# A graph network with GRU cells on one core: the exit through a transposing transfer instead of TensorE transposes

## The chip, the cores and the metric

One core of one Trainium2 chip. The metric is the device time of the kernel in microseconds; smaller is better. All times are of one launch that computes all 64 graphs.

## The reference, cut to what matters

```python
# x (64, 128, 128), adj (64, 128, 128), nodemask (64, 128), weight (5, 128, 128)
h = jnp.maximum(_layernorm(x, axis=-1), 0.0)
A = (adj != 0).astype(x.dtype)
for l in range(5):
    m = jnp.einsum('bnd,de->bne', h, weight[l])
    agg = jnp.einsum('bij,bid->bjd', A, m)
    gi, gh = agg @ w_ih.T + b_ih, h @ w_hh.T + b_hh      # split into r, z, n
    r = sigmoid(i_r + h_r); z = sigmoid(i_z + h_z)
    n = tanh(i_n + r * h_n)
    h = (1.0 - z) * n + z * h
return x + h * nodemask[..., None]
```

## The kernel before

**Tiling.** Four graphs of 128 nodes make a group, so there are 16 groups (`G`). A group with one of its 5 layers is an item, and there are 80 items. The state `hT[g]` of a group is kept feature-major (128 features on the partitions, 4 x 128 nodes along the free side, f32). Beside it `hT_hl[g]` holds the same state as two f16 halves, high and low, because each product is made of three f16 matmuls (high x high, low x high, high x low; `product`, L249). The aggregation over edges needs the state node-major (`nat`), and it gets there through a transposing transfer of both halves (`turn_h`, L203 to L211). The first state goes the other way with `turn_h0`.

**Order.** `item_order` (L26) lists the 80 items. Two items of one group are at least 6 places apart. The sixteen last-layer items (`LEAVING`) have the places k = 54, 59, 60, 64, 65, 66, 69, 70, 71, 72, 74, 75, 76, 77, 78, 79. Each engine has its instructions written out in one loop over steps 0 to 83 (80 items and `TAIL` = 4), and runs them in that order. Only semaphores tie the engines together.

**One step s on each engine:**

- TensorE (PE): with `step - 3` in `LEAVING` first `output` (L295), four f32 transposes of 128x128 into the one PSUM bank `ps_x`; then `from_h(s)` (z, r, n products of the state: 9 matmuls of 512 columns, into `ps_z`, `ps_r`, `ps_hn`), `aggregate(s+1)` (8 matmuls of 128 columns), `from_agg(s)` (9 matmuls of 512 columns: r, n, z). `from_h(s)` waits in `ps_z` for `zdiff(s-3)`, in `ps_r` for the sigmoid of s-1 and in `ps_hn` for `rhn(s-1)`.
- ScalarE (ACT): `agg_high(s+1)` L337, `sigmoid_r(s)` L341, `h_high(s-2)` L361 (f16 high half of the new state; not for last-layer items), `sigmoid_z(s)` L347 in place in PSUM, `tanh(s)` L354.
- VectorE (DVE): `agg_low(s+1)` L450, `rhn(s)` L458, `pre_n(s)` L464, `zdiff(s-1)` L470; with `step - 3` in `LEAVING` then `result(s-3)` L479, four instructions of 128x128 that take the transposed state from `ps_x`, multiply by the mask and add `x_in`. Results therefore fall into steps 57; 62, 63; 67 to 69; 72 to 75; 77 to 82.
- GpSimd (POOL): `update(s-1)` L596 (h = n + z*(h-n)), `difference(s)` L590, `h_low(s-1)` L603 (f16 low half; not for last-layer items). These are tensor_tensor instructions with all operands in SBUF.
- SyncE (SP) issues loads, transposing transfers and stores from one list sorted by planned step: `turn_h` at `max(k + 3.4, nxt - 2.5)`, where nxt is the place of the group's next layer, `store(k)` at k + 5.0, loads 14 steps ahead.

**Around the exit.** `ps_x` has one holder at a time (`holders`, `take_x_bank`, L161 to L176): `output` of one item waits for `y_ready` of the item before it. All the four other DVE instructions of a step take one tensor from PSUM; `result` too takes `ps_x` from PSUM and `x_in` from SBUF. `h_lo_ready` counts kept items only, hence `KEPT_UP_TO`.

Of the kernel before, what the change touches and what calls it, by code (L numbers as in the profile page):

```python
# [40 lines left out]
def gnn_kernel(nc, x, adj, mask, weight_t, w_ih_t, w_hh_t, b_ih, b_hh, out):  # L41
# [8 lines left out]
    FIRST_AT = [AT[g, 0] for g in range(G)]  # L50
    assert FIRST_AT == sorted(FIRST_AT)
    LEAVING = [k for k, (g, l) in enumerate(ORDER) if l == L - 1]
    KEPT_UP_TO = [sum(l < L - 1 for _, l in ORDER[:k + 1]) for k in range(ITEMS)]

    x_g = x.rearrange("(g b) n d -> g n b d", b=GRAPHS)
    adj_g = adj.rearrange("(g b) i j -> g i b j", b=GRAPHS)
# [2 lines left out]
    with ExitStack() as ctx:  # L59
# [3 lines left out]
        def ring(name, n, shape, dt=F32):  # L63
            return [sb(f"{name}{i}", shape, dt) for i in range(n)]
# [7 lines left out]
        def sems(name, n):  # L72
            return [sem(f"{name}{i}") for i in range(n)]
# [12 lines left out]
        scale, unscale = sb("scale", [P, 1]), sb("unscale", [P, 1])  # L86
        masks = sb("masks", [P, G, GRAPHS])

        ADJ_RING, NAT0_RING, NAT_RING, STAT_RING, Z_RING = 6, 3, 4, 3, 3
        x_in = ring("x_in", G, [P, GRAPHS, P])  # L90
        adj_in = ring("adj_in", ADJ_RING, [P, COLS])
        edges = ring("edges", G, [P, COLS], F16)
        hT = ring("hT", G, [P, COLS])
        hT_hl = ring("hT_hl", G, [P, 2, COLS], F16)
        nat0 = ring("nat0", NAT0_RING, [P, 2 * GRAPHS, P], F16)
        nat = ring("nat", NAT_RING, [P, 2 * GRAPHS, P], F16)
        agg_hl = ring("agg_hl", 2, [P, 2, COLS], F16)
        r_sb, t_sb, n_sb, d_sb = (ring(name, 2, [P, COLS]) for name in "rtnd")
# [8 lines left out]
        w_loaded, wih_loaded, whh_loaded, b_loaded = sem("w_loaded"), sem("wih_loaded"), sem("whh_loaded"), sem("b_loaded")  # L107
        mask_loaded, stored = sem("mask_loaded"), sem("stored")
        x_loaded, adj_loaded = sems("x_loaded", G), sems("adj_loaded", ADJ_RING)
        h0T_loaded, nat_loaded = sems("h0T_loaded", NAT0_RING), sems("nat_loaded", NAT_RING)  # L110

        zeroed, ones_ready = sem("zeroed"), sem("ones_ready")
# [10 lines left out]
        h0_ready = sem("h0_ready")  # L123

        agg_done, r_done, z_done = sem("agg_done"), sem("r_done"), sem("z_done")
        hn_done, in_done, out_done = sem("hn_done"), sem("in_done"), sem("out_done")
        agg_hi_ready, agg_lo_ready = sem("agg_hi_ready"), sem("agg_lo_ready")
        r_ready, z_ready, n_ready = sem("r_ready"), sem("z_ready"), sem("n_ready")
        rhn_ready, pre_n_ready = sem("rhn_ready"), sem("pre_n_ready")
# [3 lines left out]
        def graph(t, b):  # L133
            return t[:, b * P:(b + 1) * P]
# [25 lines left out]
        for step in range(ITEMS + TAIL):  # L160
            holders += [("v", v) for v, at in LATE_V.items() if at == step]  # L161
            holders += [("norm", g) for g in range(G) if norm_step[g] == step]
            holders += [("out", k) for k in LEAVING if k + 3 == step]

        def take_x_bank(eng, kind, which):
            i = holders.index((kind, which))
            if i == 0:
                return
            kind, which = holders[i - 1]
            if kind == "norm":  # L170
                eng.wait_ge(nat0_hi_ready, which + 1)
                eng.wait_ge(nat0_lo_ready, which + 1)
            elif kind == "v":
                eng.wait_ge(v_lo_ready, which + 1)
            else:
                eng.wait_ge(y_ready, LEAVING.index(which) + 1)  # L176


        comes_back = sorted((AT[g, l + 1], k) for k, (g, l) in enumerate(ORDER) if l < L - 1)
# [4 lines left out]
        @block.sync  # L184
        def _(sp):
            def load_x(g):
                sp.dma_start(x_in[g][:, :, :], x_g[g]).then_inc(x_loaded[g], DMA)

            def load_adj(g):
                if g >= ADJ_RING:  # L190
                    sp.wait_ge(edges_ready, g - ADJ_RING + 1)
                sp.dma_start(graphs(adj_in[g % ADJ_RING][:, :]), adj_g[g]).then_inc(adj_loaded[g % ADJ_RING], DMA)

            def load(g):
                load_x(g)
                load_adj(g)

            def turn_h0(g):
                sp.wait_ge(nat0_lo_ready, g + 1)
                sp.dma_start_transpose(hT_hl[g].rearrange("p i (g c) -> p (i g) c", g=GRAPHS),  # L200
                                       flat(nat0[g % NAT0_RING])).then_inc(h0T_loaded[g % NAT0_RING], DMA)

            def turn_h(k):  # L203
                g, l = ORDER[k]
                nxt = AT[g, l + 1]
                i = NAT_OF[nxt]
                sp.wait_ge(h_lo_ready, KEPT_UP_TO[k])
                if i >= NAT_RING:
                    sp.wait_ge(agg_done, comes_back[i - NAT_RING][0] + 1)
                sp.dma_start_transpose(nat[i % NAT_RING][:, :, :],  # L210
                                       hT_hl[g].rearrange("p i c -> p (i c)")).then_inc(nat_loaded[i % NAT_RING], DMA)  # L211

            def store(k):
                g = ORDER[k][0]
                sp.wait_ge(y_ready, LEAVING.index(k) + 1)
                sp.dma_start(out_g[g], x_in[g][:, :, :]).then_inc(stored, DMA)

            for g in range(4):
                load(g)
            plan = [(k + 5.0, 3, store, k) for k in LEAVING]  # L220
            plan += [(max(k + 3.4, nxt - 2.5), 1, turn_h, k) for nxt, k in comes_back]
            plan += [(nat_lo_step[g] + (1.7 if g >= EARLY else g * 0.1), 0, turn_h0, g) for g in range(G)]
            plan += [(max(-0.9, FIRST_AT[g] - 14) + g * 0.01, 2, load, g) for g in range(4, G)]
            for _, _, do, which in sorted(plan, key=lambda p: p[:2]):
                do(which)
                if do is load and which == 5:
                    sp.dma_start(masks[:, :, :], mask.rearrange("g p b -> p g b")).then_inc(mask_loaded, DMA)
            sp.wait_ge(stored, G * DMA)

        @block.tensor  # L230
        def _(pe):
# [23 lines left out]
            def from_h(k):  # L255
                g, l = ORDER[k]
                hl, z = hT_hl[g], ps_z[k % Z_RING]
                if l == 0:
                    pe.wait_ge(h0T_loaded[g % NAT0_RING], (g // NAT0_RING + 1) * DMA)
                    if k == 0:  # L260
                        pe.wait_ge(whh_lo_ready, 1)
                        pe.wait_ge(v_lo_ready, 1)
                else:
                    pe.wait_ge(h_lo_ready, KEPT_UP_TO[AT[g, l - 1]])
                if k >= Z_RING:
                    pe.wait_ge(zdiff_ready, k - Z_RING + 1)
                elif k >= 1:
                    pe.wait_ge(v_lo_ready, k + 1)
                product(z, whh_hl, 1, hl, True, False)
                if k >= 1:  # L270
                    pe.wait_ge(r_ready, k)
                product(ps_r, whh_hl, 0, hl, True, False)
                if k >= 1:
                    pe.wait_ge(rhn_ready, k)
                product(ps_hn, whh_hl, 2, hl, True, True).then_inc(hn_done, 1)
# [16 lines left out]
                nc.tensor.matmul(v_bank(layer)[:, 0:W3], wt[:, layer, :], wih[:, :],  # L292
                                 start=True, stop=True).then_inc(v_done, 1)

            def output(k):  # L295
                g = ORDER[k][0]
                pe.wait_ge(h_ready, k + 1)
                take_x_bank(pe, "out", k)
                for b in range(GRAPHS):
                    last = nc.tensor.transpose(graph(ps_x, b), graph(hT[g], b), ident[:, :])  # L300
                last.then_inc(out_done, 1)

            pe.wait_ge(ident_ready, 1)
            for i in range(WARM_UP):
                nc.tensor.transpose(graph(ps_r, i % GRAPHS), ident[:, :], ident[:, :])
# [6 lines left out]
            nc.tensor.matmul(ps_hn[:, 0:GATES], ones[:, :], squares[:, :], start=True, stop=True).then_inc(squares_done, 1)  # L312
            aggregate(0)
            for step in range(ITEMS + TAIL):
                if step - 3 in LEAVING:
                    output(step - 3)
                if step < ITEMS:
                    from_h(step)
                    if step + 1 < ITEMS:
                        aggregate(step + 1)  # L320
                    from_agg(step)
                for layer, at in LATE_V.items():
                    if at == step:
                        v_product(layer)

        @block.scalar
        def _(act):
# [27 lines left out]
                                     scale=unscale[:, 0:1]).then_inc(n_ready, 1)  # L355

            def h_high(k):
                g, l = ORDER[k]
                if l < L - 1:
                    act.wait_ge(h_ready, k + 1)  # L360
                    nc.scalar.copy(hT_hl[g][:, HI, :], hT[g][:, :]).then_inc(h_hi_ready, 1)  # L361

            def v_high(layer):
                act.wait_ge(v_done, layer + 1)
# [52 lines left out]
        def _(dve):  # L417
# [53 lines left out]
                                        ALU.mult).then_inc(zdiff_ready, 1)  # L471

            def result(k):
                g = ORDER[k][0]
                dve.wait_ge(out_done, LEAVING.index(k) + 1)
                if k == LEAVING[0]:
                    dve.wait_ge(mask_loaded, DMA)
                for b in range(GRAPHS):
                    last = nc.vector.scalar_tensor_tensor(out=x_in[g][:, b, :], in0=graph(ps_x, b),  # L479
                                                          scalar=masks[:, g, b:b + 1], in1=x_in[g][:, b, :],  # L480
                                                          op0=ALU.mult, op1=ALU.add)
                last.then_inc(y_ready, 1)
# [85 lines left out]
        def _(pool):  # L568
# [28 lines left out]
                                        ALU.add).then_inc(h_ready, 1)  # L597

            def h_low(k):
                g, l = ORDER[k]  # L600
                if l < L - 1:
                    pool.wait_ge(h_hi_ready, KEPT_UP_TO[k])
                    nc.gpsimd.tensor_tensor(hT_hl[g][:, LO, :], hT[g][:, :], hT_hl[g][:, HI, :],  # L603
                                            ALU.subtract).then_inc(h_lo_ready, 1)

            nc.gpsimd.memset(table_in[:, :], 0.0).then_inc(zeroed, 1)
            nc.gpsimd.memset(ident[:, :], 0.0).then_inc(zeroed, 1)
# [55 lines left out]
```

## Time and profile before

| | us |
|---|---|
| median of 3 runs | 430.05 |
| lowest, highest | 429.62, 433.83 |
| the profiled execution's own time | 430.19 |
| its span, first to last instruction | 428.3 |
| mean granted TensorE clock, share of full | 0.954 |

The profile is of one execution. PE rows have modelled ends, so the start of a matmul is the firmer number. PEld is the weight load, which lies beside PE. "SPq" is the queue in which SyncE issues transfers. A duration of an engine's row runs from its start to its end and so includes time in which the instruction had begun but could not go on. A row "xN" merges N instructions.

### The profile page before, as it was taken

What the parts mean: (1) busy time and instruction counts of PE and PEld (TensorE: products, weight loads), DVE (VectorE), ACT (ScalarE), POOL (GpSimd) and SP (SyncE); (2) the same over time, 40 slices, a digit from 0 to 9 for tenths busy, and PEclk for the clock granted to TensorE, in tenths of its full rate; (3) what the DMA queues carried; (4) which work ended last, traced back from release to release, by engine and by line L of the source; (5) the groups of instructions that cost most, each with busy time, mean ns of one, the idle gap of its engine ahead of it and who ended that gap; (6) DMA issues with size and microseconds to landing.
All of it is one profiled execution on the core that took longest, in us unless ns stands there. A gap on an engine that the chain in (4) does not pass through costs nothing. (4 is left out here: it accounts for less than half of the span.)

```text
span 428.3 us, 6453 instructions
## 1 busy us (share of the span) xinstructions
PE 379.4 (89%) x2176; PEld 194.5 (45%) x2176; DVE 304.1 (71%) x624; ACT 279.4 (65%) x414; POOL 311.9 (73%) x281
## 2 busy tenths in 40 slices
PE   6658899999999999999999999999799699579652
PEld 5323454545454545455555545555354244235221
DVE  3997788888888888888888887666466446536543
ACT  3454677878788887878787878777376336326420
POOL 2247699999999999999999999887466246334332
PEclk9699899999999999999999999999899889989985
DMA  9693246180625445464432434445034315222003
GB/s 240 145 166 61 51 99 137 37 171 2 126 48 96 78 92 81 87 87 82 91 75 50 63 61 62 86 62 111 27 70 78 51 39 109 49 73 52 24 24 98
DMA packets 112639, 34.72 MB, mean 81 GB/s; under 512 B 87648, under 2 KB 112480, under 8 KB 112608
## 3 DMA queue, kind: packets, MB, share of 16 engines
q1 hardware_dynamic: 111888, 33.60, 40.5%
q10 hardware_dynamic: 720, 0.72, 0.6%
q8 instruction: 17, 0.28, 0.3%
q14 instruction: 14, 0.11, 0.1%
HBM read 9.15 MB, written 4.19 MB: 31 GB/s over the span
## 5 line engine op out<-in xcount | busy, mean ns | idle before, releaser
L596 POOL TENSOR_TENSOR hT<-n,d 128x512 f32<-128x512 f32 x80 | 101.6, 1270 | 64.8 <-DVE d L470 64.7
L450 DVE TENSOR_TENSOR agg_hl<-ps_agg,agg_hl 128x512 f16<-128x512 f32 x80 | 55.1, 689 | 80.5 <-ACT agg_hl L337 79.4
L590 POOL TENSOR_TENSOR d<-hT,n 128x512 f32<-128x512 f32 x80 | 104.1, 1302 | 1.6 <-ACT n L354 1.6
L603 POOL TENSOR_TENSOR hT_hl<-hT,hT_hl 128x512 f16<-128x512 f32 x64 | 74.2, 1160 | 23.0 <-ACT hT_hl L361 22.5
L337 ACT CAST agg_hl<-ps_agg 128x512 f16<-128x512 f32 x80 | 46.8, 585 | 62.9 <-PE ps_agg L246 61.9
L354 ACT ACTIVATE n<-t,bih,unscale 128x512 f32<-128x512 f32 x80 | 65.0, 813 | 32.5 <-DVE t L464 32.5
L458 DVE SCALAR_TENSOR_TENSOR t<-ps_hn,bhn,r 128x512 f32<-128x512 f32 x80 | 59.9, 748 | 15.4 <-ACT r L341 11.7
L341 ACT ACTIVATE r<-ps_r,bsum,unscale 128x512 f32<-128x512 f32 x80 | 62.3, 779 | 10.5 <-PE ps_r L253 5.9
L347 ACT ACTIVATE ps_z<-ps_z,bsum,unscale 128x512 f32<-128x512 f32 x80 | 60.0, 750 | 7.7 <-PE ps_z L253 7.2
L464 DVE TENSOR_TENSOR t<-ps_in,t 128x512 f32<-128x512 f32 x80 | 55.4, 692 | 8.3
L470 DVE TENSOR_TENSOR d<-ps_z,d 128x512 f32<-128x512 f32 x80 | 54.6, 683 | 2.9 <-POOL d L590 2.3
L245 PE MATMUL ps_agg<-edges,nat 128*128 128x128 f16 x320 | 45.0, 221 | 3.6 <-DVE nat L444 3.6
L246 PE MATMUL ps_agg<-edges,nat 128*128 128x128 f16 x320 | 44.9, 221 | 0.0
L361 ACT CAST hT_hl<-hT 128x512 f16<-128x512 f32 x64 | 39.1, 611 | 5.6 <-POOL hT L596 5.1
L300 PE MATMUL ps_x<-ident,hT 128*128 128x128 f32 x64 | 11.5, 310 | 29.9 <-DVE x_in L479 29.9
L245 PEld LDWEIGHTS ps_agg<-edges,nat 128*128 128x128 f16 x320 | 31.7, 99 | 13.5 <-DVE nat L444 3.7
L251 PE MATMUL ps_z<-hT_hl,whh_hl 128*128 128x512 f16 x80 | 31.6, 395 | 6.0 <-DMA hT_hl<-nat 6.0
L246 PEld LDWEIGHTS ps_agg<-edges,nat 128*128 128x128 f16 x320 | 31.7, 99 | 9.8 <-issue 0.8
L251 PE MATMUL ps_hn<-hT_hl,whh_hl 128*128 128x512 f16 x80 | 31.7, 396 | 1.0 <-DVE t L458 1.0
L253 PE MATMUL ps_z<-hT_hl,whh_hl 128*128 128x512 f16 x80 | 32.4, 404 | 0.0
L251 PE MATMUL ps_r<-hT_hl,whh_hl 128*128 128x512 f16 x80 | 32.4, 404 | 0.0
L252 PE MATMUL ps_r<-hT_hl,whh_hl 128*128 128x512 f16 x80 | 32.2, 402 | 0.0
(87 smaller groups left out, 718.4 us busy)
## 6 DMA issues: line engine op xcount, KB each, us to landing
x_in<-in_x SPq DMA_DIRECT2D x16, 256.0 KB, 3.4
adj_in<-in_adj SPq DMA_DIRECT2D x16, 256.0 KB, 4.8
out<-x_in SPq DMA_DIRECT2D x16, 256.0 KB, 2.3
nat<-hT_hl SPq DMA_TRANSPOSE x64, 3.2
wt<-in_weight_t ACTq DMA_DIRECT2D x1, 320.0 KB, 4.4
hT_hl<-nat SPq DMA_TRANSPOSE x16, 3.1
wih<-in_w_ih_t ACTq DMA_DIRECT2D x1, 192.0 KB, 3.2
whh<-in_w_hh_t ACTq DMA_DIRECT2D x1, 192.0 KB, 5.4
```

The costliest lines, as they stand in the source:

```text
L245: nc.tensor.matmul(graph(ps_agg, b), src[:, b, :], graph(edges[g], b), start=True, stop=False)
L246: last = nc.tensor.matmul(graph(ps_agg, b), src[:, GRAPHS + b, :], graph(edges[g], b), start=False, stop=True)
L251: nc.tensor.matmul(ps[:, :], w_hi, hl[:, HI, :], start=start, stop=False)
L341: nc.scalar.activation(r_sb[k % 2][:, :], ps_r[:, :], ACT.Sigmoid, bias=bsum[:, 0:1], scale=unscale[:, 0:1]).then_inc(r_ready, 1)
L347: nc.scalar.activation(z[:, :], z[:, :], ACT.Sigmoid, bias=bsum[:, 1:2], scale=unscale[:, 0:1]).then_inc(z_ready, 1)
L354: nc.scalar.activation(n_sb[k % 2][:, :], t_sb[k % 2][:, :], ACT.Tanh, bias=bih[:, 2:3], scale=unscale[:, 0:1]).then_inc(n_ready, 1)
L450: nc.vector.tensor_tensor(agg_hl[k % 2][:, LO, :], ps_agg[:, :], agg_hl[k % 2][:, HI, :], ALU.subtract).then_inc(agg_lo_ready, 1)
L458: nc.vector.scalar_tensor_tensor(out=t_sb[k % 2][:, :], in0=ps_hn[:, :], scalar=bhn[:, 0:1], in1=r_sb[k % 2][:, :], op0=ALU.add, op1=ALU.m ...
L464: nc.vector.tensor_tensor(t_sb[k % 2][:, :], ps_in[:, :], t_sb[k % 2][:, :], ALU.add).then_inc(pre_n_ready, 1)
L590: nc.gpsimd.tensor_tensor(d_sb[k % 2][:, :], hT[g][:, :], n_sb[k % 2][:, :], ALU.subtract).then_inc(diff_ready, 1)
L596: nc.gpsimd.tensor_tensor(hT[g][:, :], n_sb[k % 2][:, :], d_sb[k % 2][:, :], ALU.add).then_inc(h_ready, 1)
L603: nc.gpsimd.tensor_tensor(hT_hl[g][:, LO, :], hT[g][:, :], hT_hl[g][:, HI, :], ALU.subtract).then_inc(h_lo_ready, 1)
```

## The change

The last layer is treated like the others: its state is split into the f16 halves too (`h_high` and `h_low` now run for all items), and a new `turn_out(k)` on SP turns both halves node-major by a transposing transfer into a ring of two buffers `nat_out`, planned at step k + 2.0. PE's `output` is gone, with its transposes and its use of `ps_x`. `result(k)` stays at DVE's step k + 3. It now has eight instructions instead of four: four add mask x high half to `x_in`, then, after a wait for those, four add mask x low half. Both tensor operands of these (`nat_out`, f16, and `x_in`, f32) are in SBUF, and so is the output.

```diff
-    KEPT_UP_TO = [sum(l < L - 1 for _, l in ORDER[:k + 1]) for k in range(ITEMS)]
...
+        nat_out = ring("nat_out", OUT_RING, [P, 2 * GRAPHS, P], F16)
...
-            holders += [("out", k) for k in LEAVING if k + 3 == step]
...
-                sp.wait_ge(h_lo_ready, KEPT_UP_TO[k])
+                sp.wait_ge(h_lo_ready, k + 1)
...
+            def turn_out(k):
+                g, i = ORDER[k][0], LEAVING.index(k)
+                sp.wait_ge(h_lo_ready, k + 1)
+                if i >= OUT_RING:
+                    sp.wait_ge(y_ready, i - OUT_RING + 1)
+                sp.dma_start_transpose(nat_out[i % OUT_RING][:, :, :],
+                                       hT_hl[g].rearrange("p i c -> p (i c)")).then_inc(out_loaded[i % OUT_RING], DMA)
...
             plan = [(k + 5.0, 3, store, k) for k in LEAVING]
+            plan += [(k + 2.0, 1, turn_out, k) for k in LEAVING]
...
-            def output(k):
-                g = ORDER[k][0]
-                pe.wait_ge(h_ready, k + 1)
-                take_x_bank(pe, "out", k)
-                for b in range(GRAPHS):
-                    last = nc.tensor.transpose(graph(ps_x, b), graph(hT[g], b), ident[:, :])
-                last.then_inc(out_done, 1)
...
             for step in range(ITEMS + TAIL):
-                if step - 3 in LEAVING:
-                    output(step - 3)
                 if step < ITEMS:
                     from_h(step)
...
             def h_high(k):
-                g, l = ORDER[k]
-                if l < L - 1:
-                    act.wait_ge(h_ready, k + 1)
-                    nc.scalar.copy(hT_hl[g][:, HI, :], hT[g][:, :]).then_inc(h_hi_ready, 1)
+                g = ORDER[k][0]
+                act.wait_ge(h_ready, k + 1)
+                nc.scalar.copy(hT_hl[g][:, HI, :], hT[g][:, :]).then_inc(h_hi_ready, 1)
...
             def result(k):
-                g = ORDER[k][0]
-                dve.wait_ge(out_done, LEAVING.index(k) + 1)
-                if k == LEAVING[0]:
+                g, i = ORDER[k][0], LEAVING.index(k)
+                dve.wait_ge(out_loaded[i % OUT_RING], (i // OUT_RING + 1) * DMA)
+                if i == 0:
                     dve.wait_ge(mask_loaded, DMA)
                 for b in range(GRAPHS):
-                    last = nc.vector.scalar_tensor_tensor(out=x_in[g][:, b, :], in0=graph(ps_x, b),
+                    last = nc.vector.scalar_tensor_tensor(out=x_in[g][:, b, :], in0=nat_out[i % OUT_RING][:, b, :],
+                                                          scalar=masks[:, g, b:b + 1], in1=x_in[g][:, b, :],
+                                                          op0=ALU.mult, op1=ALU.add)
+                last.then_inc(half_y_ready, 1)
+                dve.wait_ge(half_y_ready, i + 1)
+                for b in range(GRAPHS):
+                    last = nc.vector.scalar_tensor_tensor(out=x_in[g][:, b, :], in0=nat_out[i % OUT_RING][:, GRAPHS + b, :],
                                                           scalar=masks[:, g, b:b + 1], in1=x_in[g][:, b, :],
                                                           op0=ALU.mult, op1=ALU.add)
                 last.then_inc(y_ready, 1)
...
             def h_low(k):
-                g, l = ORDER[k]
-                if l < L - 1:
-                    pool.wait_ge(h_hi_ready, KEPT_UP_TO[k])
-                    nc.gpsimd.tensor_tensor(hT_hl[g][:, LO, :], hT[g][:, :], hT_hl[g][:, HI, :],
-                                            ALU.subtract).then_inc(h_lo_ready, 1)
+                g = ORDER[k][0]
+                pool.wait_ge(h_hi_ready, k + 1)
+                nc.gpsimd.tensor_tensor(hT_hl[g][:, LO, :], hT[g][:, :], hT_hl[g][:, HI, :],
+                                        ALU.subtract).then_inc(h_lo_ready, 1)
```

## Rows read from the trace of the kernel before

**Rows 1.** The page: busy time by engine, and the granted clock in 40 slices.
```profile
PE 379.4 (89%) x2176; PEld 194.5 (45%) x2176; DVE 304.1 (71%) x624; ACT 279.4 (65%) x414; POOL 311.9 (73%) x281
PEclk9699899999999999999999999999899889989985
```

**Rows 2.** Windows, one middle stretch: us, busy us by engine (instructions), PEclk, DMA share.
```profile
220.00:260.00 40.00, 40.00 (x240) 20.36 (x239) 33.53 (x66) 32.78 (x50) 38.21 (x34) 1.00 0.36 62
```

**Rows 3.** Waits of PE: us in total, times, longest.
```profile
PE ps_x L300 <- DVE x_in L479: 29.9, 11, 2.9
```

**Rows 4.** Timeline of ACT, steps 60 to 63 and 72, 73: start, duration.
```profile
293.41 0.78 ACT L341 ACTIVATE r<-ps_r,bsum,unscale 128x512 f32<-128x512 f32 x1
297.75 0.78 ACT L341 ACTIVATE r<-ps_r,bsum,unscale 128x512 f32<-128x512 f32 x1
302.51 0.78 ACT L341 ACTIVATE r<-ps_r,bsum,unscale 128x512 f32<-128x512 f32 x1
312.04 0.78 ACT L341 ACTIVATE r<-ps_r,bsum,unscale 128x512 f32<-128x512 f32 x1
...
362.27 0.78 ACT L341 ACTIVATE r<-ps_r,bsum,unscale 128x512 f32<-128x512 f32 x1
370.11 0.78 ACT L341 ACTIVATE r<-ps_r,bsum,unscale 128x512 f32<-128x512 f32 x1
```

**Rows 5.** Timeline of all engines, steps 57 to 59, around the first result.
```profile
276.74 0.60 PE L300 MATMUL ps_x<-ident,hT 128*128 128x128 f32 x4
...
281.10 0.61 ACT L361 CAST hT_hl<-hT 128x512 f16<-128x512 f32 x1
...
282.96 1.23 SPq L210 DMA_TRANSPOSE nat<-hT_hl  x1
...
283.29 1.12 DVE L479 SCALAR_TENSOR_TENSOR x_in<-ps_x,masks,x_in 128x128 f32<-128x128 f32 x4
283.45 1.27 POOL L596 TENSOR_TENSOR hT<-n,d 128x512 f32<-128x512 f32 x1 [0.52 <-DVE d L470]
...
287.14 0.38 PE L251 MATMUL ps_hn<-hT_hl,whh_hl 128*128 128x512 f16 x1
```

**Rows 6.** Lines L420 and L479: ns shortest/median/longest, first and last start.
```profile
L420 DVE TENSOR_SCALAR edges<-adj_in x16: 415/1385/1437, 10.9 to 257.6; 128x512 f16<-128x512 f32 x16
...
L479 DVE SCALAR_TENSOR_TENSOR x_in<-ps_x,masks,x_in x64: 339/342/351, 283.3 to 425.2; 128x128 f32<-128x128 f32 x64
```

**Rows 7.** Timeline of DVE and POOL around one edge matrix.
```profile
214.14 1.28 POOL L596 TENSOR_TENSOR hT<-n,d 128x512 f32<-128x512 f32 x1
214.32 1.39 DVE L420 TENSOR_SCALAR edges<-adj_in 128x512 f16<-128x512 f32 x1
...
215.37 1.47 POOL L590 TENSOR_TENSOR d<-hT,n 128x512 f32<-128x512 f32 x1
215.62 0.68 DVE L450 TENSOR_TENSOR agg_hl<-ps_agg,agg_hl 128x512 f16<-128x512 f32 x1
...
216.23 0.73 DVE L458 SCALAR_TENSOR_TENSOR t<-ps_hn,bhn,r 128x512 f32<-128x512 f32 x1
...
216.80 1.16 POOL L603 TENSOR_TENSOR hT_hl<-hT,hT_hl 128x512 f16<-128x512 f32 x1
...
217.67 0.68 DVE L470 TENSOR_TENSOR d<-ps_z,d 128x512 f32<-128x512 f32 x1
```

**Rows 8.** Timeline: a DVE instruction with both tensors in SBUF, POOL's next one.
```profile
13.88 0.61 DVE L527 SCALAR_TENSOR_TENSOR whh_hl<-whh,scale,whh_hl 128x384 f16<-128x384 f32 x1
...
17.83 0.19 POOL L572 TENSOR_SCALAR var_eps<-moment 128x4 f32<-128x4 f32 x1 [6.14 <-DVE moment L430]
```

**Rows 9.** The page, DMA issues: count, KB each, median us from issue to landing.
```profile
out<-x_in SPq DMA_DIRECT2D x16, 256.0 KB, 2.3
nat<-hT_hl SPq DMA_TRANSPOSE x64, 3.2
```

**Rows 10.** Timeline: the last matmul of step 79.
```profile
414.37 0.38 PE L253 MATMUL ps_z<-agg_hl,v_hl 128*128 128x512 f16 x1
```

More of the change, by code:

```diff
@@ L87, in gnn_kernel @@
         masks = sb("masks", [P, G, GRAPHS])
-        ADJ_RING, NAT0_RING, NAT_RING, STAT_RING, Z_RING = 6, 3, 4, 3, 3
+        ADJ_RING, NAT0_RING, NAT_RING, OUT_RING, STAT_RING, Z_RING = 6, 3, 4, 2, 3, 3
         x_in = ring("x_in", G, [P, GRAPHS, P])
@@ L109, in gnn_kernel @@
         x_loaded, adj_loaded = sems("x_loaded", G), sems("adj_loaded", ADJ_RING)
+        out_loaded = sems("out_loaded", OUT_RING)
         h0T_loaded, nat_loaded = sems("h0T_loaded", NAT0_RING), sems("nat_loaded", NAT_RING)
@@ L125, in gnn_kernel @@
         agg_done, r_done, z_done = sem("agg_done"), sem("r_done"), sem("z_done")
-        hn_done, in_done, out_done = sem("hn_done"), sem("in_done"), sem("out_done")
+        hn_done, in_done, half_y_ready = sem("hn_done"), sem("in_done"), sem("half_y_ready")
         agg_hi_ready, agg_lo_ready = sem("agg_hi_ready"), sem("agg_lo_ready")
@@ L172, in take_x_bank @@
                 eng.wait_ge(nat0_lo_ready, which + 1)
-            elif kind == "v":
+            else:
                 eng.wait_ge(v_lo_ready, which + 1)
-            else:
-                eng.wait_ge(y_ready, LEAVING.index(which) + 1)
         comes_back = sorted((AT[g, l + 1], k) for k, (g, l) in enumerate(ORDER) if l < L - 1)
@@ L263, in from_h @@
                 else:
-                    pe.wait_ge(h_lo_ready, KEPT_UP_TO[AT[g, l - 1]])
+                    pe.wait_ge(h_lo_ready, AT[g, l - 1] + 1)
                 if k >= Z_RING:
```

## The prediction, made before the changed kernel ran

> **What bounds the kernel now.** I read the busy line first, then windows, waits, and the timeline of single steps. PE is busy 89% of the span [rows 1], and in a window of the middle it is busy all of the time at full clock, with POOL at 38.2 of 40 us and DVE at 33.5 [rows 2]. There one step takes 4.33 us, the distance of two sigmoids of r (293.41 to 297.75) [rows 4]. The middle is PE's. From step 57 on it is not: the wait list shows PE standing before the exit transposes 11 times, 29.9 us in all, until DVE has emptied the one bank `ps_x` [rows 3]. A step that only makes transposes takes 4.76 us; one that waits for the bank takes 7.84 us, or 9.53 us where the halt is followed by matmuls at the lower granted clock, 1.2 instead of 2.4 GHz [rows 4]; the dips are in PEclk [rows 1]. The same sigmoid's starts show 8 such steps up to 79, and 5 of them cost the extra 1.7 us (302.51 to 312.04 is the first). PE's last matmul ends at 414.37 + 0.38 = 414.75 us [rows 10], and the tail to the end of the span is 428.3 - 414.75 = 13.5 us.
>
> **What the change removes.** The 16 x 4 transposes and all waits for `ps_x`. If nothing took their place, step 57 would start where its transposes start now, at 276.74 [rows 5], and 23 steps of 4.33 us would end PE's work at 276.74 + 99.6 = 376.3 us, 38.4 us sooner.
>
> **What it adds on ACT, POOL and SP.** ACT gets 16 casts of 0.61 us [rows 5]; in its middle pace it has 32.8 of 40 us in use while it does just this for every item [rows 2], so I cost them at nothing. POOL gets 16 low halves of 1.16 us [rows 7]: its step is 1.27 + 1.27 + 1.16 = 3.7 us, under 4.33, and so again nothing in itself; h0 and the statistics are over by then. Behind `h_low`'s wait for the cast stands POOL's next update; the cast is done in PE's shadow, since ACT's queue holds nothing that waits for it. Behind `result`'s new wait for `nat_out` stands the next `agg_low`. SP gets 16 transposes of 1.23 us each to issue [rows 5], 3.2 us to land [rows 9]. A low half is ready about 5.8 us into step k+2, as in rows 5 (behind 0.43 us of transposes step 57 starts at 277.17, and a transfer is issued at 282.96), so `nat_out` lands at 5.8 + 3.2 = 9.0 us, 1.4 us before result(k) would start, 6.1 us into step k+3 = 10.4. Behind `turn_out(k)` in SP's queue stands the `turn_h` for the item k+5: it is issued 1.3 us later and lands at about 10.3, and `aggregate(k+5)` wants it at 10.6: two steps of 4.33 and three products. A product takes 0.65 us, since step 59 starts at 277.17 + 8.66 = 285.83 and its third product at 287.14 [rows 5]. That is tight, between nothing and 2 us a time at PE's free pace, and covered if PE is held by something else. `store(k)` stands behind `turn_out(k+3)`; nobody waits for it before the tail.
>
> **What it adds on DVE, the term that decides.** Eight instructions with both tensors in SBUF replace four with one in PSUM. How long is `result`, D? Four now take 1.12 us, so 0.26 from start to start [rows 5]. Nothing in the trace shows such an instruction beside a busy POOL. The lower bound is no interference. The one instruction of this kind, L527, took 0.61 us for 384 columns while POOL stood idle (6.14 us of idle end at 17.83) [rows 8]. So D is at least 2 x 1.04 + about 0.2 for the wait between the halves = 2.3 us. The upper bound is from L420. Alone it takes 0.415 us for 512 columns, faster than any other DVE instruction of that width (0.68 to 0.75), so it reads by more than one stream; beside POOL its median is 1.385 [rows 6]. Its timeline shows taking turns: it starts at 214.32, 0.18 us after POOL's update, ends 0.3 us after that one's end, and POOL's next takes 1.47 instead of 1.27 [rows 7]. L479, with one SBUF tensor, takes 0.339 to 0.351 us throughout, POOL busy or not [rows 6]. An instruction that needs a second stream from SBUF thus seems to take turns with POOL's, one by one. The eight new ones need it. And they start exactly when POOL starts: the old result begins at 283.29 and POOL's update at 283.45, since the same `zdiff` releases both [rows 5]. POOL then has three instructions in a row (update, difference, low half). With turns: first of the eight, update (to +1.42), second, difference (to +2.84), third, low half (to +4.1), fourth (to 4.5), and the last four freely, 1.1 us. D = 5.6 us. I take this end, since L420 is the nearest row that meets POOL; D = 5.0 to 6.3 with other arrangements of the three turns.
>
> The Trainium skill (SBUF — State Buffer, "Who interferes with whom") states that a DVE instruction with two SBUF inputs contends with a GpSimd instruction that reads SBUF, and that the second one to issue waits for the whole of the first. L420's 1.385 against 0.415 us agrees for its own kind; no run here shows it yet for two SBUF inputs. By that rule D lies near the upper bound; without it, near 2.3.
>
> **From D to time.** DVE's other four need 217.67 - 215.62 + 0.60 = 2.65 us from start to start when nothing holds them [rows 7]. In an isolated result step the next `agg_low` starts at 283.29 + D, and `rhn` ends 0.61 + 0.75 later; PE wants it for `ps_hn` at 287.14 [rows 5]. PE halts D - 2.5 = 3.1 us. In a following result step DVE is saturated, and a step takes D + 2.65 = 8.25 us, 3.92 over PE's 4.33. The results that can hold PE are those of steps 57; 62, 63; 67 to 69; 72 to 75; 77: five first ones and six followers, 5 x 3.1 + 6 x 3.92 = 39.0 us. For the clock I add 5 x 5/8 x 1.7 = 5.3 us, one chance after each run of results; inside a run DVE's 8.25 us covers slower matmuls. PE ends at 376.3 + 39.0 + 5.3 = 420.6.
>
> **The tail.** After the `rhn` that PE waited for, PE needs 2.6 us to its end E (four products of 0.65). DVE meanwhile: `pre_n` and `zdiff` 1.3, result 75 (D), 2.05, result 76 (D), `zdiff` 0.6, result 77 (D - 1.0, two POOL instructions left), result 78 (2.2 free), result 79 (2.2), and a store with 2.6 to the end. The sum less 2.6 is 3D + 7.3 = 24.1 us against 13.5 now. The last transpose (low half of item 79 about 1 us before result 77 ends, then 3.2) lands about as result 78 ends, no more.
>
> **Sum.** 420.6 + 24.1 = 444.7 of span; with the 1.9 us that lie around the span (430.19 - 428.3) 446.6 us. The profiled 430.19 stands 0.1 over the median 430.05, so no correction. Prediction: 447 us, slower by 3.9%. The time moves 14 us for each us of D (11 halts and 3 in the tail).
>
> **Rivals.**
> (a) No turns with POOL. Place: `result`; price D = 2.3. For it: L527's plain 0.61 us, L479's steadiness, and that no row shows two SBUF tensors slowed. Against: L420. Then DVE's result step is 4.95 us, 0.6 over PE's; a first one costs nothing, followers take 6 x 0.6, less the slack: 3 us. Tail: low halves of 78 and 79 on POOL, cast, 3.2 us transfer, 2.3, store: about 16.8. Time: 376.3 + 3 + 16.8 + 1.9 = 398 us, perhaps 3 more for the late `nat`.
> (b) Turns by batches: DVE's four are issued closer together (0.26) than they last (0.34), so DVE keeps its place for four at a time and POOL comes in once, at the wait between the halves. D = 1.04 + 1.3 + 1.1 = 3.5, time 447 - 14 x 2.1 = 417 us. For it: nothing shows POOL entering between two such DVE instructions. Against: POOL's request is older than the second's.
> (c) The turns are cheaper than a whole POOL instruction, or one POOL instruction falls outside: D = 4.1 to 4.7, and the time comes to 430 us. The sign of the whole change flips at D = 4.4. Price against place: what the removed waits gave (2.9 us each) the longer `result` takes.
> (d) The change does what it says on PE in every case; that the transposes were hidden is excluded by rows 3.
>
> **How the numbers follow.** A measurement of this kernel tells about 1% from no change (4.3 us), which is D between 4.1 and 4.7. Chances: forecast 0.56, (a) 0.20, (b) 0.14, (c) 0.10. Faster 0.34, within 1% 0.10, slower 0.56. The range holds forecast, (b) and (c), with D up to 6.3 and some more slow clock at the top: 415 to 459 us. The forecast's own range is 438 to 459.
>
> **What would show it.** Right: L479 has 128 instructions whose mean is near 0.6 us, with three in eight near 1.4 and the others near 0.34; POOL's instructions in result steps show 1.4 to 1.5 us; PE's long waits name `ps_hn` and DVE's L458; steps in a run of results are 8.2 us apart; last matmul near 420, tail near 24. Wrong: all of L479 at 0.34 (then (a)), steps of 4.4 to 5.0; or four short ones in a row and one long POOL instruction of 2.3 (then (b)); PE waiting for `nat` (SP's queue, not DVE).

## The result and the profile after

The changed kernel took 441.14 us (median of 4, 439.92 to 443.28) against 429.84 before (4 runs). The ratio is 1.025, 95% interval 1.017 to 1.033: slower, as forecast, by 11.3 us where 17 were forecast. The whole interval lies above 1, so the loss is real, but whether it is above 2% isn't settled. The profiled execution took 440.94 us with a span of 439.1.

The page after: busy line, granted clock in 40 slices, and the chain of work that ended last, by line.

```profile
PE 377.4 (86%) x2112; PEld 188.2 (43%) x2112; DVE 359.9 (82%) x688; ACT 286.7 (65%) x430; POOL 331.5 (75%) x297
PEclk9689899999999999999999999989989888888865
...
DVE x_in L475 12%; PE ps_r L258 6%; PE ps_r L260 6%; PE ps_r L259 6%; PE ps_z L259 6%; PE ps_z L258 6%; PE ps_z L260 6%; DVE x_in L481 4%; PE ps_agg L253 3%; PE ps_agg L252 3%; PE ps_hn L258 3%; PE ps_hn L260 3%; PE ps_hn L259 3%; PE ps_in L258 3%; PE ps_in L259 3%
```

The rows of `DVE x_in L475` and L481 are the new `result`. PE has less to do and yet a smaller share, DVE went from 304.1 to 359.9 us [rows 1], and the two lines of `result` (now L475 and L481) hold 16% of the chain. The clock dips in more slices of the last third than before [rows 1].

The waits of PE after (total us, times, longest) answer to [rows 3]:

```profile
PE ps_hn L258 <- DVE t L454: 25.0, 12, 3.3
```

The 29.9 us for the bank are gone. In their place stand 25.0 us for `rhn` (L454), which is queued on DVE behind `result`. The lines of `result` after (ns shortest/median/longest, first and last start) answer to L479 [rows 6]:

```profile
L475 DVE SCALAR_TENSOR_TENSOR x_in<-nat_out,masks,x_in x64: 338/1234/1362, 283.0 to 434.9; 128x128 f32<-128x128 f16 x64
```

```profile
L481 DVE SCALAR_TENSOR_TENSOR x_in<-nat_out,masks,x_in x64: 339/347/1319, 286.2 to 436.0; 128x128 f32<-128x128 f16 x64
```

The shortest is the same 0.34 us as before; the median of the first four is 1.23. Of all 128 instructions, 41 last over 1 us. The timeline of DVE and POOL after, at the first of two results in a row, shows why:

```profile
308.70 0.68 DVE L466 TENSOR_TENSOR d<-ps_z,d 128x512 f32<-128x512 f32 x1
...
309.30 4.06 DVE L475 SCALAR_TENSOR_TENSOR x_in<-nat_out,masks,x_in 128x128 f32<-128x128 f16 x4
309.46 1.30 POOL L598 TENSOR_TENSOR hT<-n,d 128x512 f32<-128x512 f32 x1 [0.88 <-DVE d L466]
310.72 1.32 POOL L592 TENSOR_TENSOR d<-hT,n 128x512 f32<-128x512 f32 x1
312.00 1.20 POOL L604 TENSOR_TENSOR hT_hl<-hT,hT_hl 128x512 f16<-128x512 f32 x1
313.39 1.14 DVE L481 SCALAR_TENSOR_TENSOR x_in<-nat_out,masks,x_in 128x128 f32<-128x128 f16 x4
314.44 0.68 DVE L446 TENSOR_TENSOR agg_hl<-ps_agg,agg_hl 128x512 f16<-128x512 f32 x1
```

The first four instructions last 4.06 us, with one POOL instruction between each and the next; the four behind POOL's low half last 1.14. From 309.30 to 314.44, D, the length of `result`, is 5.14 us. The next result begins at 317.09, so DVE's step from one result to the next takes 7.79 us. POOL loses almost nothing: 1.30, 1.32 and 1.20 instead of 1.27, 1.27 and 1.16. The last result of the kernel starts when POOL has no work left, and its instructions are as short as before:

```profile
434.08 1.14 DVE L475 SCALAR_TENSOR_TENSOR x_in<-nat_out,masks,x_in 128x128 f32<-128x128 f16 x4 [0.99 <-DMA nat_out<-hT_hl]
```

The last matmul of the gates after, in the timeline, answers to [rows 10]:

```profile
416.50 0.38 PE L260 MATMUL ps_z<-agg_hl,v_hl 128*128 128x512 f16 x1
```

PE ends at 416.88 (414.75 before) and the tail is 439.1 - 416.88 = 22.2 us (13.5 before). So PE's end moved by 2.1 us and the tail by 8.7: that is the 10.8 us between the spans.

### The profile page after: what moved, and what is told of

The parts are those of the page before. It is cut to its first block, busy times and chain, and to the rows that moved or that the text cites. A ratio compares the mean times of both kernels' runs of the same rounds, so it can differ in the third digit from the quotient of the medians.

```text
span 439.1 us, 6435 instructions
## 1 busy us (share of the span) xinstructions
PE 377.4 (86%) x2112; PEld 188.2 (43%) x2112; DVE 359.9 (82%) x688; ACT 286.7 (65%) x430; POOL 331.5 (75%) x297
## 4 chain that ended last, share of the span: by engine, by line
PE 62%; DVE 26%; issue 5%; POOL 3%; DMA 2%; ACT 1%; SPq 0%; DVEq 0%; POOLq 0%
DVE x_in L475 12%; PE ps_r L258 6%; PE ps_r L260 6%; PE ps_r L259 6%; PE ps_z L259 6%; PE ps_z L258 6%; PE ps_z L260 6%; DVE x_in L481 4%; PE ps_agg L253 3%; PE ps_agg L252 3%; PE ps_hn L258 3%; PE ps_hn L260 3%; PE ps_hn L259 3%; PE ps_in L258 3%; PE ps_in L259 3%
## 5 line engine op out<-in xcount | busy, mean ns | idle before, releaser
L604 POOL TENSOR_TENSOR hT_hl<-hT,hT_hl 128x512 f16<-128x512 f32 x80 | 93.3, 1166 | 14.6 <-ACT hT_hl L357 13.9
L454 DVE SCALAR_TENSOR_TENSOR t<-ps_hn,bhn,r 128x512 f32<-128x512 f32 x80 | 59.8, 747 | 8.9 <-ACT r L338 6.1
L357 ACT CAST hT_hl<-hT 128x512 f16<-128x512 f32 x80 | 48.9, 611 | 11.9 <-POOL hT L598 11.4
L475 DVE SCALAR_TENSOR_TENSOR x_in<-nat_out,masks,x_in 128x128 f32<-128x128 f16 x64 | 52.7, 883 | 1.0 <-DMA nat_out<-hT_hl 1.0
L252 PE MATMUL ps_agg<-edges,nat 128*128 128x128 f16 x320 | 46.4, 225 | 4.0 <-DVE nat L440 3.7
L253 PE MATMUL ps_agg<-edges,nat 128*128 128x128 f16 x320 | 46.5, 225 | 0.0
L252 PEld LDWEIGHTS ps_agg<-edges,nat 128*128 128x128 f16 x320 | 32.2, 101 | 14.7 <-DVE nat L440 3.8
L253 PEld LDWEIGHTS ps_agg<-edges,nat 128*128 128x128 f16 x320 | 32.4, 101 | 9.7 <-issue 1.1
L258 PE MATMUL ps_z<-hT_hl,whh_hl 128*128 128x512 f16 x80 | 31.0, 388 | 6.0 <-DMA hT_hl<-nat 6.0
L260 PE MATMUL ps_r<-agg_hl,v_hl 128*128 128x512 f16 x80 | 32.1, 401 | 0.0
L258 PE MATMUL ps_in<-agg_hl,v_hl 128*128 128x512 f16 x80 | 32.1, 401 | 0.0
L259 PE MATMUL ps_r<-agg_hl,v_hl 128*128 128x512 f16 x80 | 32.1, 401 | 0.0
```

Source lines behind the costliest of these rows:

```text
L252: nc.tensor.matmul(graph(ps_agg, b), src[:, b, :], graph(edges[g], b), start=True, stop=False)
L253: last = nc.tensor.matmul(graph(ps_agg, b), src[:, GRAPHS + b, :], graph(edges[g], b), start=False, stop=True)
L258: nc.tensor.matmul(ps[:, :], w_hi, hl[:, HI, :], start=start, stop=False)
L259: nc.tensor.matmul(ps[:, :], w_lo, hl[:, HI, :], start=False, stop=False)
L260: return nc.tensor.matmul(ps[:, :], w_hi, hl[:, LO, :], start=False, stop=stop)
```

## The experiments

Every run, with its time, the end of PE's last gate matmul, and the tail from there to the end of the span (both worked out from the profile). "Single" is the time of one execution; the others are medians of four, with the ratio to the kernel before and its 95% interval. The kernel before, timed again, took 431.45 us (single) beside e1 to e4, 429.25 (median of 7) beside e5 to e7 and 429.95 (median of 7) beside e8 to e10.

| run | us | PE's end | tail |
|---|---|---|---|
| before | 429.8 | 414.8 | 13.5 |
| changed | 441.1 | 416.9 | 22.2 |
| e1, second tensor in PSUM | 399.7 (single) | 380.9 | 17.0 |
| e2, four instructions only | 416.7 (single) | 395.4 | 19.5 |
| e3, two wide instructions | 403.8 (single) | 384.7 | 17.3 |
| e4, result ahead of zdiff | 417.6 (single) | 393.2 | 22.6 |
| e5, before with two SBUF tensors | 461.7 (single) | 444.4 | 15.2 |
| e6, before, transposes late | 395.9, ratio 0.924 (0.919 to 0.928) | 380.7 | 13.5 |
| e7, x_in copied to PSUM | 404.1, ratio 0.942 (0.936 to 0.948) | 386.1 | 17.1 |
| e8, e7 with turn_out behind | 396.5, ratio 0.921 (0.917 to 0.926) | 377.7 | 17.6 |
| e9, changed, waits filled | 435.8, ratio 1.012 (1.008 to 1.017) | 409.6 | 24.0 |
| e10, e6 with the halves alone | 396.0, ratio 0.922 (0.917 to 0.926) | 383.3 | 13.5 |

The last two columns are of the one profiled execution. For e10 that was the longest of four (398.65 us; the others took 395.5 to 396.3), so its 383.3 is high.

**Is it the operands in SBUF, or the added work? (e1)**

```diff
-  in0=nat_out[...][:, b, :], scalar=masks[:, g, b:b + 1], in1=x_in[g][:, b, :]
+  in0=nat_out[...][:, b, :], scalar=masks[:, g, b:b + 1], in1=graph(ps_x, b)
```

> The changed kernel, but the second tensor of all eight instructions of a result is the idle PSUM bank ps_x instead of x_in; so x is left out of the output and the bank's old content stands in for it. Everything else stays: eight instructions, 16 more low halves on POOL, 16 more transfers. Theory (turns with POOL, because both tensors are in SBUF): all 128 instructions near 0.34 us, a result takes 2.3 us instead of 5.1, no PE wait of 3 us for rhn, 398 to 406 us. Rival (the added work itself costs the time, wherever the operands lie): 430 us or more. Second rival (the transfer queue is late): around 400 with waits of PE on nat.

399.7 us. With all the instructions and transfers of the change in place, one operand moved to PSUM takes 41 us away. The lines of `result` in this run (ns shortest/median/longest):

```profile
L475 DVE SCALAR_TENSOR_TENSOR x_in<-nat_out,masks,ps_x x64: 335/340/348, 281.7 to 393.7; 128x128 f32<-128x128 f16 x64
```

No instruction of 64 is longer than 0.35 us, and POOL works beside them as in the changed kernel. The rival (added work) is out. So is my rival (a), no turns with POOL, as a statement on the change as built: its 398 us is about what the kernel takes when the turns are gone. The second rival, a late transfer queue, holds for a small part: PE waits for `nat` here too, as e7 shows at greater length:

```profile
PE ps_agg L252 <- DMA nat<-hT_hl: 3.5, 3, 2.9
```

**Do turns go by instruction or by element? (e2, e3)**

```diff
 # e2: the second loop of result (the low half) is left out
-  dve.wait_ge(half_y_ready, i + 1)
-  for b in range(GRAPHS): ... nat_out[i % OUT_RING][:, GRAPHS + b, :] ...
 # e3: each loop of four is one instruction of 512 columns
+  nc.vector.scalar_tensor_tensor(out=xf, in0=part(nat_out[i % OUT_RING], HI), scalar=masks[:, g, 0:1], in1=xf, ...)
```

> The changed kernel, with the second four instructions of a result (the low half) left out, so the output lacks the low half of h. Theory (one turn per POOL instruction): three POOL instructions still fall between the four, a result takes 4.1 instead of 5.1 us, 426 us (422 to 431). Rival (the number of DVE instructions decides): half the work, a result of 2.6 us, about 406 us.

> The changed kernel, with each four instructions of 128 columns made one of 512 columns, the mask of the group's first graph standing for all four (the per-graph mask is left out). The same elements and the same operands in SBUF. Theory (turns go by instruction): only POOL's update can come in between, a result takes 0.6 + 1.2 + 0.7 = 2.5 us, about 404 us (398 to 410). Rival (the shared path is slow for each element): a result of 4.5 to 5 us, 435 to 441 us.

e2: half the instructions, and a result can still last 4.04 us (304.14 to 308.18), since all three POOL instructions fit between four as well:

```profile
304.14 4.12 DVE L475 SCALAR_TENSOR_TENSOR x_in<-nat_out,masks,x_in 128x128 f32<-128x128 f16 x4
308.18 0.68 DVE L446 TENSOR_TENSOR agg_hl<-ps_agg,agg_hl 128x512 f16<-128x512 f32 x1
```

The rival's 2.6 us and 406 us are out. But the time, 416.7, is 5 us under the theory's range of 422 to 431. The trace shows why: only some results meet all three POOL instructions. In five of the eleven results that can hold PE, POOL's low half comes too late to fall between the four, and the result is 1 us shorter:

```profile
378.62 3.15 DVE L475 SCALAR_TENSOR_TENSOR x_in<-nat_out,masks,x_in 128x128 f32<-128x128 f16 x4
382.01 1.16 POOL L598 TENSOR_TENSOR hT_hl<-hT,hT_hl 128x512 f16<-128x512 f32 x1 [0.65 <-ACT hT_hl L357]
```

Over the eleven, D is 3.58 us on average here and 5.13 in the changed kernel. At 14 us for each us of D this difference of 1.55 gives 22 of the 24.4 us between the two kernels. The clock moved as well: in the window from 340 to 380 us it is 0.93 here and 0.85 in the changed kernel (e9 below bears on that term).

e3: the same elements in two instructions, 403.8 us, as expected (404). The timeline:

```profile
302.21 0.74 DVE L475 SCALAR_TENSOR_TENSOR x_in<-nat_out,masks,x_in 128x512 f32<-128x512 f16 x1
302.99 1.64 DVE L478 SCALAR_TENSOR_TENSOR x_in<-nat_out,masks,x_in 128x512 f32<-128x512 f16 x1
304.55 0.68 DVE L446 TENSOR_TENSOR agg_hl<-ps_agg,agg_hl 128x512 f16<-128x512 f32 x1
```

```profile
302.38 1.70 POOL L594 TENSOR_TENSOR hT<-n,d 128x512 f32<-128x512 f32 x1 [0.52 <-DVE d L466]
304.04 1.72 POOL L588 TENSOR_TENSOR d<-hT,n 128x512 f32<-128x512 f32 x1
```

One turn instead of three: the second DVE instruction waits for POOL's update (1.64 instead of 0.74), a result lasts 2.34 us, and a step in which DVE is never idle 4.99. Now POOL waits as well: 1.70 and 1.72 instead of 1.27, for each meets a DVE instruction of 512 columns. The same elements from the same memory take 2.34 us in two instructions and 5.14 in eight, so the number of instructions that meet POOL sets the price. The mask of each graph is left out in this run; the amount of work stays.

**Does the place of the result matter? (e4)**

```diff
+                if step - 3 in LEAVING:
+                    result(step - 3)
                 if 0 <= step - 1 < ITEMS:
                     zdiff(step - 1)
-                if step - 3 in LEAVING:
-                    result(step - 3)
```

> The changed kernel with one edit on DVE: a result stands ahead of zdiff(s-1) instead of behind it. Theory: the result then no longer starts together with POOL's three instructions but 2 us later; one and a half of them are left to collide with, a result takes 3.4 to 3.7 us, a saturated step 6.3 instead of 7.8, 415 to 425 us. Rival (the place does not matter, POOL always has three instructions to fit in): 438 to 444 us.

417.6 us. The DVE timeline of the second of two results:

```profile
306.24 0.68 DVE L466 TENSOR_TENSOR d<-ps_z,d 128x512 f32<-128x512 f32 x1
...
308.89 2.45 DVE L475 SCALAR_TENSOR_TENSOR x_in<-nat_out,masks,x_in 128x128 f32<-128x128 f16 x4
311.38 1.14 DVE L481 SCALAR_TENSOR_TENSOR x_in<-nat_out,masks,x_in 128x128 f32<-128x128 f16 x4
312.43 0.68 DVE L466 TENSOR_TENSOR d<-ps_z,d 128x512 f32<-128x512 f32 x1
```

The result lasts 3.54 us and the step, from one `zdiff` to the next, 6.19. The first of the two, at 304.02, where POOL had finished its work, lasts 2.22: no turn at all. So it is the meeting with POOL, and an edit of two lines takes away more than half of what it costs in these two. Other results of this run still last up to 4.6 us, and the tail is as long as in the changed kernel.

**Does it happen outside the changed kernel? (e5)**

```diff
 # in the kernel before
-  last = nc.vector.scalar_tensor_tensor(out=x_in[g][:, b, :], in0=graph(ps_x, b), ...
+  last = nc.vector.scalar_tensor_tensor(out=x_in[g][:, b, :], in0=graph(hT[g], b), ...
```

> The kernel before, with the PSUM operand of its four result instructions replaced by hT of the same group in SBUF (f32, feature-major): what is added to x is the state in the wrong layout, the transposes still run but their output isn't used. Theory (two tensors from SBUF take turns with POOL in any kernel): the four instructions take about 4.1 us instead of 1.1, the waits for ps_x grow by 3 us each, 468 us (455 to 480). Rival (what is slow is special to the changed kernel: the f16 operand, its transfers or the low halves): 430 us.

461.7 us, 32 more than before, with no f16 operand, no added transfer and no added low half. The result's line and PE's wait for the bank:

```profile
L479 DVE SCALAR_TENSOR_TENSOR x_in<-hT,masks,x_in x64: 337/349/1360, 282.4 to 456.5; 128x128 f32<-128x128 f32 x64
```

```profile
PE ps_x L300 <- DVE x_in L479: 48.0, 12, 4.9
```

The expected 468 was 6 us high: most results here meet two instructions of POOL, not three, and last 3.1 rather than 4.1 us, so the longest wait grows from 2.9 to 4.9 us, not by 3. Of the thirteen results up to step 79, ten last 3.1 us. Seven of these have no low half in their step, since the item before is one of the last layer. In the other three the low half waits for its cast on ACT and comes after the result, as in step 62:

```profile
306.06 3.14 DVE L479 SCALAR_TENSOR_TENSOR x_in<-hT,masks,x_in 128x128 f32<-128x128 f32 x4
316.10 1.15 POOL L603 TENSOR_TENSOR hT_hl<-hT,hT_hl 128x512 f16<-128x512 f32 x1 [7.30 <-ACT hT_hl L361]
```

**Was transposing on PE the cost that the change set out to remove? (e6)**

```diff
 # in the kernel before
-                if step - 3 in LEAVING:
-                    output(step - 3)
                 if step < ITEMS:
                     from_h(step)
...
                     from_agg(step)
+                if step - 3 in LEAVING:
+                    output(step - 3)
```

> The kernel before with one edit on PE: the four exit transposes of a step stand behind from_agg instead of ahead of from_h. All else stays, the output is the whole computation. Theory (the 30 us of PE's waits came from asking for the bank 3 us too early, not from transposing as such): no waits for ps_x, 23 steps of 4.33 us plus 13 times 0.43 us of transposes, PE ends at 382, 397 us (394 to 402). Rival (the wait only moves: result then comes late for agg_low, or something else shows): 405 to 430 us.

395.9 us, 7.6% under before, with the same 64 transposes. Steps with transposes take 4.77 us, the others 4.33, and the clock stays at full up to the tail. The old 29.9 us [rows 3] came from asking for the bank at the start of a step, up to 2.9 us before DVE had emptied it. Three waits of 6.4 us in all are left, in the tail.

**Is the idea of the change sound with the operands placed otherwise? (e7, e8)**

```diff
 # e7: on ACT, behind sigmoid_z; the first four instructions write ps_x, the second four read it
+            def x_to_psum(k): ...
+                nc.scalar.copy(ps_x[:, :], flat(x_in[g])).then_inc(x_copied, 1)
 # e8: e7 and
-            plan += [(k + 2.0, 1, turn_out, k) for k in LEAVING]
+            plan += [(k + 2.6, 1, turn_out, k) for k in LEAVING]
```

> The changed kernel, complete, but ACT first copies x_in of the group into the idle PSUM bank; the first four instructions add mask x high half to it there, the second four add mask x low half and write x_in. So each has one tensor in SBUF and one in PSUM. Theory: no turns, a result takes 2.3 us, DVE's step 4.95, 400 us (396 to 408), near the run with the idle bank. Rival (ACT's added copy of 0.6 us and its wait hold tanh and the steps): 410 us or more.

> The complete version with x_in in PSUM, with turn_out planned at k + 2.6 instead of k + 2.0, so behind the turn_h of the item k+5 in SP's queue instead of ahead of it. That version showed PE waiting for nat 5.8 us in 3 places where steps took 9.75 and 5.99 instead of 4.33. Theory (turn_h stood behind turn_out's wait for the low half): these waits go, PE ends 5 us sooner, 399 us (396 to 402). Rival (nat is late from the number of transfers in flight, or nat_out then comes late by 1.3 us and DVE waits for it): 402 to 406 us.

e7: 404.1 us, the complete output, no turns (line L493: 340/342/349 ns). It is 4 over the middle of its range, and the waits say why; the first row is a wait from the start of the kernel, which the changed kernel has too:

```profile
PE ps_z L259 <- DMA hT_hl<-nat: 6.0, 2, 3.4
PE ps_agg L253 <- DMA nat<-hT_hl: 5.8, 3, 3.9
```

In SP's queue `turn_h` stands behind `turn_out`, which waits for the low half. Around the longest of these waits:

```profile
345.71 1.23 SPq L217 DMA_TRANSPOSE nat_out<-hT_hl  x1
347.00 0.57 SPq L223 DMA_DIRECT2D out<-x_in  x1
347.66 1.28 SPq L209 DMA_TRANSPOSE nat<-hT_hl  x1
349.49 1.37 SPq L217 DMA_TRANSPOSE nat_out<-hT_hl  x1
350.94 2.14 SPq L209 DMA_TRANSPOSE nat<-hT_hl  x1
```

e8 changes the order, the second wait is gone from its list, PE ends 8.3 us sooner and the time is 396.5 us, at the edge of what was expected (396 to 402). So another order in SP's list cures the late `nat`. Through which mechanism isn't shown. The wait of 3.9 us ended with the transfer issued at 347.66, which took 6.4 us to land, against a median of 3.2; in e8 the transfer issued at 345.35 took 3.2. So the rival's cause, the number of transfers in flight, is not excluded beside the late issue. In the changed kernel a late `nat` cost next to nothing (0.3 us of PE's waits), because PE was held by `rhn` anyway.

**What does the clock cost? (e9)**

```diff
+                if k - 5 in LEAVING:
...
+                    for _ in range(14 if k - 6 in LEAVING else 10):
+                        nc.tensor.matmul(ps_x[:, :], whh_hl[:, HI, 0:P], hl[:, HI, :], start=True, stop=True)
                 if k >= 1:
                     pe.wait_ge(rhn_ready, k)
```

> The changed kernel, complete, with 10 or 14 idle matmuls of 512 columns (2.2 or 3.0 us, into the unused bank ps_x) ahead of the product that waits for rhn, in the steps where a result makes PE wait 2.6 or 3.5 us. The wait is filled with work instead of standing. Theory (part of PE's loss is the lower granted clock behind each halt, 6 to 7 us of the 40): the granted clock stays at full in the windows from 340 to 400, 435 us (432 to 438). Rival (the slower matmuls are all hidden beside DVE's longer steps): 439 to 443 us.

435.8 us: PE was given 134 useless matmuls and the kernel became 5.3 us faster than the changed one (433.6 to 436.3 against 439.9 to 443.3). Windows of the changed kernel, and below of e9 (us; busy us of PE, PEld, DVE, ACT, POOL with instructions; PEclk; DMA share; GB/s):

```profile
340.00:380.00 40.00, 30.21 (x150) 14.04 (x148) 34.21 (x56) 18.88 (x28) 20.55 (x17) 0.85 0.47 88
380.00:400.00 20.00, 15.23 (x65) 6.48 (x64) 19.69 (x32) 8.62 (x13) 10.59 (x9) 0.78 0.33 72
```

```profile
340.00:380.00 40.00, 38.02 (x210) 18.03 (x209) 36.89 (x60) 20.00 (x30) 22.20 (x18) 1.00 0.51 90
380.00:400.00 20.00, 20.00 (x112) 9.81 (x111) 18.25 (x30) 10.57 (x16) 11.31 (x9) 1.00 0.45 98
```

PE's end moved from 416.9 to 409.6, so about 7.3 us of the changed kernel's loss on PE was the clock; 1.8 us of that was lost again in the tail. This split is of one execution of each. The profiled one of the changed kernel had a mean granted clock of 0.927, the other three 0.942 to 0.945 at about the same times, so the 5.3 us between the medians is the firmer number.

**Do the added halves cost anything? (e10)**

```diff
 # in e6, h_high and h_low as in the change, for all items
-                g, l = ORDER[k]
-                if l < L - 1:
-                    act.wait_ge(h_ready, k + 1)
-                    nc.scalar.copy(hT_hl[g][:, HI, :], hT[g][:, :]).then_inc(h_hi_ready, 1)
+                g = ORDER[k][0]
+                act.wait_ge(h_ready, k + 1)
+                nc.scalar.copy(hT_hl[g][:, HI, :], hT[g][:, :]).then_inc(h_hi_ready, 1)
...
```

> The kernel before with the exit transposes behind from_agg, plus one part of the change alone: the f16 halves of the last layer too (16 more casts on ACT, 16 more low halves on POOL), which nothing reads. Complete output. Theory (they fit beside PE's 4.33 us and only the tail sees two of them): 396 to 398 us against 395.9 without. Rival (POOL at 3.7 of 4.33 us is too full, update comes late): 401 us or more.

396.0 us against 395.9: nothing that can be measured.

## Why the prediction was right, step by step

**The direction and the mechanism held.** The deciding step was to take the upper bound for `result`, from the one instruction that met POOL [rows 6, 7]. The changed kernel's 1.23 us against 0.34 in e1, and e5 in the kernel before, show it. The Trainium skill (SBUF — State Buffer, "Who interferes with whom") says that such an instruction of DVE and one of POOL that reads SBUF exclude each other: the port pair that they share is locked. On DVE's side these runs agree, for f16 with f32 and for f32 with f32: a 0.34 us instruction takes up to 1.36 us beside one of 1.27. On POOL's side they show less than the length of the DVE instruction: 0.03 to 0.05 us beside one of 0.34.

**D was mis-sized: 5.6 forecast, 5.14 measured.** I had let each DVE instruction push POOL by 0.2 us, as L420 did [rows 7], and expected POOL at 1.4 to 1.5 us. It shows 1.30, 1.32 and 1.20. A DVE instruction of 128 columns holds POOL up by 0.03 to 0.05 us, one of 512 by 0.43 (e3); L420 was neither in length nor in kind the same. At 14 us for each us of D this is 6.4 us, and the time came out 6.1 below the forecast (440.94 for the profiled execution against 447). The other errors are smaller and offset each other, as the next two paragraphs show.

**PE's side.** With D = 5.14 my terms give 5 x 2.64 + 6 x 3.46 = 34.0 us of halts over the 376.3 of free pace, so 410.3; PE ended at 416.9. The 6.6 us between stand against a clock term forecast at 5.3, and e9 puts it at about 7.3. In the trace PE's waits for `rhn` add up to 25.0 us, not 34.0, because my halts are reckoned from DVE's pace and so contain matmuls that ran at the lower clock. But the part with the clock was argued too simply: I allowed slow matmuls to cost only behind the last result of a run. That the sum agrees does not show that split, and no run separates it. I also took the price of 1.7 us from five steps of the kernel before, of which four took 9.5 us and the fifth 9.1, so it is a little high.

**The tail.** 3D + 7.3 = 22.7 us, measured 22.2. DVE waited only 1.0 us for the last `nat_out`.

**Added work at nothing.** That was right for the halves (e10) and, in the changed kernel, for a late `nat`. The bound of 0 to 2 us a time for it holds on average in e7 (5.8 us in 3 places), but one wait lasted 3.9, because its transfer took 6.4 us to land where I had reckoned with 3.2.

**The rivals.** (a) gave 398 us; e1, which takes just the turns away, gave 399.7. (b), turns by batches, is refuted by the timeline after: POOL's update comes in after the first instruction, and no POOL instruction is held for four. (c), D from 4.1 to 4.7, was near but not met. The point at which the change breaks even, forecast at D = 4.4, is borne out: on a line through the changed kernel (5.13, 441.1 us) and e2 (3.58, 416.7 us) the 429.8 us of the kernel before stand at 4.4. This is an estimate from two kernels that also differ in their low halves.

**What the forecast did not see.** I read [rows 3] as the price of PE's transposes. e6 shows that it was the price of their place in the queue: with them behind `from_agg` the kernel before gains 33 us, and the best version of the change, e8, has nothing over that (396.5 against 395.9). My rival (d) took these waits as proof that the transposes were not hidden; they showed only where the bank was asked for.

## What to carry to other kernels

Before moving an operand from PSUM to SBUF, look at what GpSimd does at that moment: in these runs a VectorE instruction with both tensors in SBUF waited about as long as a whole GpSimd instruction each time that it met one, so it was the number of meetings that cost. One operand in PSUM took the cost away (441 to 400 us); fewer and wider instructions (404) took most of it, and a place in the queue where GpSimd has less to do (418) took somewhat over half. And when an engine waits for a buffer that it asks for at the head of its step, try the request at the end of the step before building another path.

## What the runs showed of the hardware that was not expected

- Where both engines have instructions waiting, the turns alternate one by one, and they are very unequal: VectorE's instruction of 0.34 us becomes 1.24 to 1.36, GpSimd's of 1.27 becomes 1.30 to 1.32. With 512 columns on VectorE both pay: 0.74 becomes 1.64 and 1.27 becomes 1.70 to 1.72.
- Filling TensorE's waits with useless matmuls made the kernel 5.3 us faster, with the granted clock at 1.00 instead of 0.85 and 0.78 in two windows.
- A transposing transfer that mostly lands 3.2 us after its issue (median) took 6.4 us in e7, and PE stood 3.9 us for it.
